# Context of a gated cross-attention layer turned by transposing DMA and joined from 16-bit planes, against turned by TensorE

## The chip, the cores and the metric

One Trainium2 chip, one of its cores. The metric is the device time of one launch in microseconds (us).

## The reference

32 batches; x is (32, 100, 512), the context (32, 361, 512), all float32. Cut to what matters:

```python
# attention with 16 heads of 32, 64 features per head
q = heads(layernorm(x), Wq, bq);  k = heads(ctx, Wk, bk);  v = heads(ctx, Wv, bv)
q_prime = relu(einsum('bhnd,fd->bhnf', q, Wqf))
k_prime = relu(einsum('bhnd,fd->bhnf', k, Wkf)) * mask[:, None, :, None]
kv  = einsum('bhnf,bhne->bhfe', k_prime, v)
qkv = einsum('bhmf,bhfe->bhme', q_prime, kv)
out = qkv / (einsum('bhmf,bhf->bhm', q_prime, sum(k_prime, 2))[..., None] + 1e-8)
x = x + tanh(g_xattn[0]) * (merge(out) @ Wo.T + bo)
# feed-forward with 8-bit activations and ternary weights (w_gv 4096 x 512, w_out 512 x 2048)
x = x + tanh(g_ffn[0]) * ffn(layernorm(x))
```

## The kernel before, in words

Two stages follow each other on one core. The **attention stage** runs over 8 groups of 4 batches (`NG`, `GB`); the **feed-forward stage** runs over 25 tiles of 128 rows. Each engine has its own program, written out by hand, and engines meet at semaphores alone; the order of the calls in each engine's `group` function is the order of its work. A batch's turn on TensorE is called a slot here. Groups have modes: "sum" for the first two (batches 0 to 7), "gv" for the next four, "out" and "last" for the rest.

Every float32 operand of the large products is split into a high and a low part, so `split_matmul` (L1260) issues three matmuls for one. That needs the context with its 512 features on the partitions. `ctxT` holds it, high and low part, in two buffers by batch parity; `ctx_nat` holds the rows as they lie in memory, in two buffers.

A slot of batch b in the kernel before, by engine:

- **TensorE** (`group`, L1413): in the first slot of a group a transpose of one batch of normalised x ahead of each of the four `keys` (L1387); after the keys, 8 transposes of the context of batch b+1 (tiles 0 and 1, `transpose_ctx`, L1333), `mapped_keys` (feature map of the keys) for tiles 0 and 1 (64 matmuls of 32 rows, L1409), `kv(b-1)` (L1353, 96 matmuls), `mapped_keys` for tile 2, `attend(b-1)` (L1372), then `values` (L1394) for three tiles, with four more context transposes after the first. The first slot of a group ends with the q projection and its feature map (L1496).
- **ScalarE** (`group`, L782): four copies of keys with bias (L796), the high part of the context in three pieces between other work (`hi_ctx`, L685), the lower half of the feature maps (`kmap_lower_out`, L709), `kv_copy`, `denominators` (L714), and either three `magnitudes` (sums of absolute weights, groups 0 and 1) or one `ternary_bf16` (L734).
- **VectorE** (`group`, L1089): `reciprocals` and `attn_rows` of batch b-2, the low part in three pieces (`lo_ctx`, L941), the upper half of the feature maps (`kmap_upper_out`, L997), `ternary` (L1001), the three values with mask and bias (L1155). `row_statistics` of the next group's x stand at the end of slot 1, `normalize` at the end of slot 2.
- **POOL** (`group`, L639): `masked_bias_and_ones` (L588): the masked bias once the values of the batch before are out, the ones once its kv is done.
- **SP** issues nearly all DMAs (`group`, L502): in each slot weight loads (`load_w`, L398), the context two batches ahead (`load_ctx`, L377), the attention rows (`store_attn`, L392), and from group 2 on the turned ternary weights (`store_w`, L423: wait for the ternary values, two transposing DMAs, wait for both, store, wait for the store).

Eight banks of PSUM are handed out in rings. `T_RING` (L257) has two banks for transposes of x and of the context; `M_RING` (L263) has four for keys, feature maps, Wo in group 1, values, q and its map; kv and attend have two more. `wait_emptied` (L290) makes TensorE wait for the eviction of the job that held a bank before. `kmap` has 5 tiles of 1024 columns: tiles 0 and 1 of the keys are double-buffered, tile 2 is not (`kmap_tile`, L349).

```python
                            elif turns:
                                transpose_ctx(g, mode, r + 1, 0)
                                transpose_ctx(g, mode, r + 1, 1)
...
                            if not opening:
                                pe.wait_ge(kt_ok, (b + 1) * KC)
                                mapped_keys(g, r, (0, 1))
                                kv(b - 1)
                                mapped_keys(g, r, (2,))
```

## Time and profile before

| | |
|---|---|
| Runs shown | 1267.87, 1268.2 and 1273.37 us; median 1268.2 |
| Profiled execution | 1267.5 us |
| Its span in the profile | 1265.8 us, 29193 instructions |
| Busy, share of the span | TensorE 98%, its weight loads 77%, VectorE 60%, ScalarE 44%, POOL 20% |
| HBM | 79.83 MB read, 19.40 MB written |

The span runs from the first to the last instruction of the one execution that was profiled. In the rows below PE is TensorE, PEld its weight loads, DVE is VectorE, ACT is ScalarE, POOL is GpSimd, SP is SyncE and SPq its DMA queue; L12 is line 12 of the kernel. `m_banks` and `bank` are PSUM. Many matmuls are in flight at once, so the duration of one is longer than the time by which it moves the next: the chain of waits tells the latter.

### The profile page before, as it was taken

The page shows a single profiled execution, that of the slowest core. Times are in us where ns is not written, and L with a number is a line of the kernel's source. Part 1 is how long each engine was busy: PE and PEld are TensorE (multiplying, and loading weights), DVE is VectorE, ACT ScalarE, POOL GpSimd, SP SyncE. Part 2 cuts the span into 40 slices and gives each one's busy share as a digit, 9 for nine tenths or more (in the row PEclk, how much of TensorE's full clock was granted, in tenths as well). Part 3 has the DMA queues.
Part 4 walks back from the last instruction along what each step waited for, and adds up shares of the span by engine and source line. Part 5 has one row for each costly group of instructions (what it writes and reads, how often), then busy time and mean ns, then how long its engine had stood idle before and what let it go on. Part 6 is the DMA issues. An engine that isn't in the chain of part 4 may idle for free.

```text
span 1265.8 us, 29193 instructions
## 1 busy us (share of the span) xinstructions
PE 1236.0 (98%) x12580; PEld 977.0 (77%) x12580; DVE 760.4 (60%) x1327; ACT 550.6 (44%) x958; POOL 251.8 (20%) x208
## 2 busy tenths in 40 slices
PE   7999999999999999999999999999998999999987
PEld 6898989989888898998889899888854555555543
DVE  5255526645653663565357346535689888888874
ACT  4445454443434344343433434444354455454542
POOL 1011102000110110010011001001224344443431
PEclk9999999999999999999999999999999999999999
DMA  6234414332222333222333322252445444344423
GB/s 184 90 118 144 128 48 143 95 91 65 65 81 76 89 101 90 64 66 75 80 79 109 95 58 72 73 173 57 129 148 118 119 103 124 95 113 116 105 50 84
DMA packets 181034, 123.80 MB, mean 98 GB/s; under 512 B 121826, under 2 KB 146954, under 8 KB 180778
## 3 DMA queue, kind: packets, MB, share of 16 engines
q1 hardware_dynamic: 180682, 121.87, 35.1%
q8 instruction: 100, 1.64, 0.5%
q14 instruction: 28, 0.23, 0.1%
q10 hardware_dynamic: 224, 0.07, 0.0%
HBM read 79.83 MB, written 19.40 MB: 78 GB/s over the span
## 4 chain that ended last, share of the span: by engine, by line
PE 91%; DVE 5%; DMA 1%; issue 1%; POOL 1%; ACT 1%; SPq 0%; ACTq 0%; DVEq 0%
PE m_banks L1263 16%; PE m_banks L1265 15%; PE m_banks L1264 15%; PE m_banks L1523 7%; PE bank L1367 7%; PE m_banks L1409 7%; PE bank L1560 5%; PE bank L1523 3%; PE bank L1342 3%; PE m_banks L1496 2%; PE bank L1382 2%; PE bank L1263 1%; PE bank L1265 1%; PE bank L1264 1%; DVE u L1067 1%
## 5 line engine op out<-in xcount | busy, mean ns | idle before, releaser
L796 ACT ACTIVATE kT_qT<-m_banks,bias_col 128x361 f32<-128x361 f32 x128 | 71.8, 564 | 239.0 <-PE m_banks L1265 239.0
L1263 PE MATMUL m_banks<-ctxT_hi,wkT_hi 128*128 128x362 f32 x512 | 172.0, 336 | 0.3 <-issue 0.3
L1155 DVE SCALAR_TENSOR_TENSOR vones<-m_banks,maskT,bv_masked 128x512 f32<-128x512 f32 (+1 forms) x96 | 72.0, 750 | 163.7 <-PE m_banks L1265 162.0
L1264 PE MATMUL m_banks<-ctxT_lo,wkT_hi 128*128 128x362 f32 x512 | 168.2, 329 | 0.0
L1265 PE MATMUL m_banks<-ctxT_hi,wkT_lo 128*128 128x362 f32 x512 | 167.8, 328 | 0.0
L946 DVE TENSOR_TENSOR ctxT_lo<-bank,ctxT_hi 128x512 fp32r<-128x512 f32 (+1 forms) x95 | 62.8, 661 | 171.7 <-ACT ctxT_hi L691 171.5
L1263 PE MATMUL m_banks<-wvT_hi,ctxT_hi 128*128 128x512 f32 (+1 forms) x384 | 157.8, 411 | 0.0
L595 POOL TENSOR_TENSOR bv_masked<-bv_bc,maskT 128x1536 f32<-128x1536 f32 x32 | 89.8, 2808 | 330.3 <-DVE vones L1155 325.1
L1265 PE MATMUL m_banks<-wvT_hi,ctxT_lo 128*128 128x512 f32 (+1 forms) x384 | 151.2, 394 | 0.0
L1264 PE MATMUL m_banks<-wvT_lo,ctxT_hi 128*128 128x512 f32 (+1 forms) x384 | 150.8, 393 | 0.0
L1523 PE MATMUL m_banks<-wgvT,hT 128*128 128x512 bf16 x560 | 128.7, 379 | 9.8 <-DVE u L1067 9.7
L1523 PEld LDWEIGHTS m_banks<-wgvT,hT 128*128 128x128 bf16 x560 | 53.9, 98 | 77.4 <-DVE u L1067 13.2
L999 DVE TENSOR_SCALAR kmap<-m_banks 128x512 f32<-128x512 f32 (+1 forms) x96 | 63.4, 688 | 77.3 <-PE m_banks L1409 76.9
L1263 PEld LDWEIGHTS m_banks<-ctxT_hi,wkT_hi 128*128 128x128 f32 x512 | 96.3, 188 | 6.6 <-issue 5.5
L1264 PEld LDWEIGHTS m_banks<-ctxT_lo,wkT_hi 128*128 128x128 f32 x512 | 96.9, 189 | 0.7
L1265 PEld LDWEIGHTS m_banks<-ctxT_hi,wkT_lo 128*128 128x128 f32 x512 | 96.6, 189 | 0.0
L1367 PE MATMUL bank<-vones,kmap 128*64 128x33 f32 (+1 forms) x3072 | 95.8, 223 | 0.4 <-DVE vones L1155 0.4
L1409 PE MATMUL m_banks<-fmap_k,kT_qT 32*128 32x64 f32 (+1 forms) x3072 | 95.4, 268 | 0.8 <-DVE kmap L999 0.8
L1560 PE MATMUL bank<-woutT,uT 128*128 128x512 bf16 x400 | 90.5, 380 | 4.6 <-DMA uT<-uq 3.1
L1367 PEld LDWEIGHTS bank<-vones,kmap 128*64 128x64 f32 (+1 forms) x3072 | 92.2, 138 | 3.0 <-issue 0.9
L599 POOL COPY vones<-maskT 128x48 f32<-128x48 f32 x32 | 8.8, 275 | 426.7 <-PE bank L1367 426.7
L1409 PEld LDWEIGHTS m_banks<-fmap_k,kT_qT 32*128 32x128 f32 (+1 forms) x3072 | 86.6, 180 | 7.8 <-ACT kT_qT L796 5.0
(148 smaller groups left out, 2197.3 us busy)
## 6 DMA issues: line engine op xcount, KB each, us to landing
w_stage<-in_L_ffn_w_gv SPq DMA_DIRECT2D x32, 512.0 KB, 4.0
ctx_nat<-in_ctx SPq DMA_DIRECT2D x31, 512.0 KB, 5.0
w_stage<-in_L_ffn_w_out SPq DMA_DIRECT2D x16, 512.0 KB, 4.3
ctx_nat<-in_ctx SPq DMA_DIRECT2D x32, 210.0 KB, 5.3
attn_scratch<-attn_sb SPq DMA_DIRECT2D x32, 200.0 KB, 3.9
attn_in<-attn_scratch SPq DMA_DIRECT2D x25, 256.0 KB, 3.1
x_in<-in_x SPq DMA_DIRECT2D x25, 256.0 KB, 3.5
out_dram<-o_sb SPq DMA_DIRECT2D x25, 256.0 KB, 2.3
```

The costliest lines, as they stand in the source:

```text
L595: pool.tensor_tensor(bv_masked[:], bv_bc[:].rearrange("p (o h) -> p o h", o=1).to_broadcast((P, NT, H)), mask_of(b, H), ALU.mult).then_inc ...
L796: nc.scalar.activation(kT[:, c, :], m_bank(("kt", r, c))[:, 0:SK], ACT.Identity, bias=bias_col[:, 1, c:c + 1]).then_inc(kt_ok, 1)
L946: nc.vector.tensor_tensor(lo, t_bank(mode, ("ctx", r, j))[:].rearrange("p (c t) -> p c t", c=KC)[:, :, 0:n], hi.bitcast(F32), ALU.subtract ...
L999: nc.vector.tensor_scalar(kmap_half(b, j, 1), kmap_banks(j, 1), 0.0, None, ALU.max).then_inc(kmap_upper, 1)
L1155: nc.vector.scalar_tensor_tensor(value_columns(j, n), m_bank(("v", r, j))[0:n, :].rearrange("p (h e) -> p h e", e=HD), maskT[0:n, j, b:b + ...
L1263: nc.tensor.matmul(out_, lh, rh, start=(k == 0), stop=False)
L1264: nc.tensor.matmul(out_, lh, rl, start=False, stop=False)
L1265: last = nc.tensor.matmul(out_, ll, rh, start=False, stop=(k == len(steps) - 1))
L1367: last = nc.tensor.matmul(kv_bank(b)[q * FD:(q + 1) * FD, p * HV:(p + 1) * HV], kmap[0:n, kmap_tile(b, j), f0:f0 + FD], vones[0:n, j, h * ...
L1409: last = nc.tensor.matmul(dst[k][0:n, cols], kT[rows, c, t0:t0 + n], fmap_k[rows, :], start=True, stop=True)
L1523: last = nc.tensor.matmul(gv_pair(n)[w][:], hT[:, t % 2, c, :], wgvT[j // 2][:, c, 2 * w + j % 2, :], start=(c == 0), stop=(c == KC - 1))
L1560: last = nc.tensor.matmul(out_bank(t)[:], uT[:, t % 2, k, :], woutT[:, k, :], start=(k == 0), stop=(k == HC - 1))
```

## The change

- **Turning.** SP's `load_ctx` goes. `turn_ctx(b)` issues one transposing DMA from memory: 368 rows of the context, read as 1024 words of 16 bits each, land with the word index on the partitions (128 x 8 x 368). `part_planes(b)` then copies on chip, in four DMAs of 64 partitions, the even and the odd words into two planes: the lower and upper 16 bits of each feature.
- **Joining.** POOL (`lower_halves`) and ScalarE (`upper_halves`) write the two planes into alternate 16-bit words of `ctx_bits`, which is then the float32 context with features on the partitions. ScalarE makes its high part in one operation of 4 x 361 columns, VectorE its low part in one more (`hi_ctx`, `lo_ctx`).
- **Space.** The two planes and the turned words lie in `ctx_nat`, the joined context in tiles 0 and 1 of `kmap`; the feature maps use tiles 2 to 4 alone, so kv of the batch before comes ahead of the first maps on TensorE.
- **Banks.** The values move to the two T banks, x transposes to the M banks.
- **Weights.** `store_w` is cut in two: `turn_w` issues the transposing DMAs in the batch's slot, `store_w` stores them in the next slot; SP no longer waits for the store there.
- **Normalisation.** `row_statistics` and `normalize` move from the ends of slots 1 and 2 to slots 2 and 3, behind the attention rows.
- Batch 0 is still turned by TensorE.

The diff, cut:

```diff
+                    def turn_ctx(b):
+
+                        if b >= 2:
+                            sp.wait_ge(planes_ld, (b - 1) * 64)
+                        row = min(b * SK, B * SK - SKX)
+                        sp.dma_start(turned_ctx, ctx_rows[row:row + SKX, :], transpose=True).then_inc(ctx_turned, 16)
+
+                    def part_planes(b):
+
+                        sp.wait_ge(ctx_turned, b * 16)
...
+                            sp.wait_ge(upper_ok, b - 1)
+                            sp.wait_ge(lower_ok, b - 1)
+                        skip = b * SK - min(b * SK, B * SK - SKX)
+                        for w in range(2):
+                            for i in range(2):
+                                sp.dma_start(planes[i * P // 2:(i + 1) * P // 2, w, :, 0:SK],
+                                             turned_ctx[w:P:2, i:2 * KC:2, skip:skip + SK]).then_inc(planes_ld, 16)
...
                         for r in range(GB):
+                            b = g * GB + r
+                            if b + 1 < B:
+                                part_planes(b + 1)
+                            if b > SUM_GROUPS * GB:
+                                store_w(b - SUM_GROUPS * GB - 1)
                             if r == 1 and mode != "last":
                                 load_x(g + 1)
                             load_w(g, mode, r)
-                            if r < 2:
-                                load_ctx(g, r + 2)
-                            elif mode != "last":
-                                load_ctx(g + 1, r - 2)
...
                             if b >= 2:
                                 store_attn(b - 2)
+                            if b + 2 < B:
+                                turn_ctx(b + 2)
...
                             if mode != "sum":
-                                store_w(g, mode, r)
-
-                                sp.wait_ge(w_st, ((g - SUM_GROUPS) * GB + r + 1) * 16)
+                                turn_w(b - SUM_GROUPS * GB)
...
+                        if 0 < b < B - 1:
+                            lower_halves(b + 1)
                         if b:
                             pool.wait_ge(kv_mm, b)
...
+                    def lower_halves(n):
+
+                        pool.wait_ge(planes_ld, n * 64)
+                        if n >= 2:
+                            pool.wait_ge(ctx_lo, NT + n - 1)
+                        pool.tensor_copy(halves[:, :, 0:SK, 0], planes[:, 0, :, 0:SK]).then_inc(lower_ok, 1)
...
+                        nc.scalar.activation(halves[:, :, 0:SK, 1], planes[:, 1, :, 0:SK], ACT.Copy).then_inc(upper_ok, 1)
...
+                        nc.scalar.activation(ctxT[n % 2][0][:, :, 0:SK], ctx_bits[:, :, 0:SK], ACT.Copy).then_inc(ctx_hi, 1)
...
-                                if turns:
-                                    hi_ctx(g, mode, r + 1, 0)
+                                kv_copy(b - 1)
                                 for j in range(NT - 1):
                                     kmap_lower_out(b, j)
-                                if turns:
-                                    hi_ctx(g, mode, r + 1, 1)
-                                kv_copy(b - 1)
-                                kmap_lower_out(b, NT - 1)
                                 denominators(b - 1)
...
+                                if turns:
+                                    upper_halves(b + 1)
+                                kmap_lower_out(b, NT - 1)
+                                if turns:
+                                    hi_ctx(b + 1)
...
+                        nc.vector.tensor_tensor(lo, ctx_bits[:, :, 0:SK], hi.bitcast(F32), ALU.subtract).then_inc(ctx_lo, 1)
...
+                            if r == 2 and mode != "last":
+                                row_statistics(g + 1)
+                            if r == 3 and mode != "last":
+                                normalize(g + 1)
...
+                                if not opening and j == 0:
+                                    dve.wait_ge(kmap_mm, 2 * b + 2)
+                                    kmap_upper_out(b, NT - 1)
+                                    if turns and t < 0:
+                                        lo_ctx(b + 1)
...
-                            pe.wait_ge(ctx_lo, (b + 1) * NT)
+                            pe.wait_ge(ctx_lo, NT + b)
...
-                            elif turns:
-                                transpose_ctx(g, mode, r + 1, 0)
-                                transpose_ctx(g, mode, r + 1, 1)
                             else:
-                                project(1)
-                            if not opening:
+                                if b == B - 1:
+                                    t_take(g, ("wo", r, 0))
+                                    project(1)
+                                kv(b - 1)
                                 pe.wait_ge(kt_ok, (b + 1) * KC)
                                 mapped_keys(g, r, (0, 1))
-                                kv(b - 1)
-                                mapped_keys(g, r, (2,))
...
                             for j in range(NT):
...
                                 values(g, r, j)
...
-                                elif j == 0 and turns:
-                                    transpose_ctx(g, mode, r + 1, 2)
+                                elif j == 0:
...
+                                    mapped_keys(g, r, (2,))
```

## Rows read from the trace of the kernel before

**Rows 1.** The page: busy us, share of the span, instructions
```profile
PE 1236.0 (98%) x12580; PEld 977.0 (77%) x12580; DVE 760.4 (60%) x1327; ACT 550.6 (44%) x958; POOL 251.8 (20%) x208
```

**Rows 2.** Windows: stretch, length, busy us by engine, granted clock, DMA share, GB/s
```profile
390.93:415.35 24.42, 24.42 (x321) 22.12 (x321) 6.82 (x10) 9.85 (x19) 0.27 (x1) 1.00 0.08 19
...
62.00:896.00 834.00, 834.00 (x10303) 745.16 (x10302) 437.31 (x621) 348.38 (x667) 104.75 (x72) 1.00 0.32 91
```

**Rows 3.** The chain in time order, one plain slot, and two pieces of others
```profile
32.62 0.44 PE bank L1342 x4
...
399.16 0.87 PE bank L1342 x8
400.03 1.94 PE m_banks L1409 x64
401.97 2.92 PE bank L1367 x96
404.90 0.90 PE m_banks L1409 x32
405.80 0.85 PE bank L1382 x32
406.64 0.43 PE m_banks L1263
407.07 0.23 PE m_banks L1264
...
409.63 0.36 PE bank L1342 x4
```

**Rows 4.** The context transposes' line: duration of one, min/median/max
```profile
L1342 PE MATMUL bank<-ident,ctx_nat x380: 251/272/477, 4.8 to 883.0; 128*128 128x128 f32 x128, 105*128 105x105 f32 x62
```

**Rows 5.** Timeline and groups of ScalarE
```profile
L739 ACT ACTIVATE ternb<-w_stage 128x1024 bf16<-128x1024 f32 x24 | 25.4, 1058 | 1.4 <-DVE w_stage L1009 0.8
...
L746 ACT ACTIVATE aT_hi<-attn_in 128x512 fp32r<-128x512 f32 x25 | 15.7, 628 | 43.1 <-PE bank L1265 43.1
...
406.71 2.03 ACT L721 ACTIVATE recip<-bank 32x400 f32<-32x400 f32 x4 [0.25 <-PE bank L1382]
```

**Rows 6.** Groups, lines and timeline of VectorE
```profile
L946 DVE TENSOR_TENSOR ctxT_lo<-bank,ctxT_hi 128x512 fp32r<-128x512 f32 x64 | 44.3, 692 | 160.9 <-ACT ctxT_hi L691 160.7
...
L946 DVE TENSOR_TENSOR ctxT_lo<-bank,ctxT_hi 128x420 fp32r<-128x420 f32 x31 | 18.5, 595 | 10.8 <-ACT ctxT_hi L691 10.8
...
L1047 DVE SCALAR_TENSOR_TENSOR h<-x,mv,wn_bc x25: 740/962/1685, 884.6 to 1221.0; 128x512 f32<-128x512 f32 x25
...
L972 DVE TENSOR_SCALAR x_nat<-x_nat,x_mv,x_rstd x32: 535/536/2982, 17.8 to 779.1; 100x512 f32<-100x512 f32 x32
...
440.67 4.35 DVE L972 TENSOR_SCALAR x_nat<-x_nat,x_mv,x_rstd 100x512 f32<-100x512 f32 x4
```

**Rows 7.** Groups and timeline of POOL
```profile
L595 POOL TENSOR_TENSOR bv_masked<-bv_bc,maskT 128x1536 f32<-128x1536 f32 x32 | 89.8, 2808 | 330.3 <-DVE vones L1155 325.1 <-DVE maskT L940 5.3
...
L660 POOL TENSOR_SCALAR uround<-u,us 128x1024 f32<-128x1024 f32 x50 | 55.5, 1123 | 159.5 <-DVE us L1086 159.5
...
404.97 0.27 POOL L599 COPY vones<-maskT 128x48 f32<-128x48 f32 x1 [22.66 <-PE bank L1367]
```

**Rows 8.** DMA issues: KB of each, median us from issue to landing
```profile
ctx_nat<-in_ctx SPq DMA_DIRECT2D x31, 512.0 KB, 5.0
...
ctx_nat<-in_ctx SPq DMA_DIRECT2D x32, 210.0 KB, 5.3
attn_scratch<-attn_sb SPq DMA_DIRECT2D x32, 200.0 KB, 3.9
...
uT<-uq SPq DMA_TRANSPOSE x50, 3.2
...
w_tile<-ternb SPq DMA_TRANSPOSE x48, 2.5
...
417.14 0.47 SPq L385 DMA_DIRECT2D ctx_nat<-in_ctx  x1
```

**Rows 9.** What the DMA queue of SP waited for: us in total, times, longest
```profile
SPq L407 <- ACT ternb L731: 171.7, 15, 32.0
```

More of the change, by code:

```diff
@@ L21 @@
 BF16 = mybir.dt.bfloat16
+U16 = mybir.dt.uint16
 ALU = mybir.AluOpType
@@ L181, in wo_bank @@
             def wo_bank(t):
-                return m_bank(("wo", GB - 2, 0)) if t == 0 else bank[WO]
+                return bank[WO]
             def out_bank(t):
@@ L201, in flamingo_gated_layer @@
             first_ld = [sem(f"first_ld{j}") for j in range(NT)]
-            ctx_ld = [sem(f"ctx_ld{i}") for i in range(2)]
+            ctx_turned, planes_ld, upper_ok, lower_ok = (sem(n) for n in ("ctx_turned", "planes_ld", "upper_ok", "lower_ok"))
             w_ld = [sem(f"w_ld{i}") for i in range(2)]
@@ L246, in turned @@
                 return (t // 2 + 1) * 16 * parts
-            def t_ring(last=False):
-                ring = [("x", 0, r) for r in range(GB)]
-                for r in range(GB):
-                    ring += [("ctx", r + 1, j) for j in range(NT) if not (last and r == GB - 1)]
-                return ring
-            T_RING = {"sum": t_ring(), "gv": t_ring(), "out": t_ring(), "last": t_ring(last=True)}
+            T_RING = []
+            for r in range(GB):
+                T_RING += [("wo", r, 0)] + [("v", r, j) for j in range(NT)]
             def modes(g):
@@ L264, in flamingo_gated_layer @@
             for r in range(GB):
-                M_RING += [("kt", r, c) for c in range(KC)] + [("kmap", r, i) for i in range(2 * HPC)]
-                M_RING += [("wo", r, 0)] + [("v", r, j) for j in range(NT)]
+                for c in range(KC):
+                    M_RING += ([("x", 0, c)] if r == 0 else []) + [("kt", r, c)]
+                M_RING += [("kmap", r, i) for i in range(2 * HPC)]
                 M_RING += [("qt", 0, c) for c in range(KC)] if r == 0 else []
                 M_RING += [("qmap", 0, p) for p in range(NP)] if r == 0 else []
-            assert not len(T_RING["sum"]) % 2 and not len(T_RING["gv"]) % 2 and not len(M_RING) % 4
+            assert not len(T_RING) % 2 and not len(M_RING) % 4
             EMPTIED = {
-                "ctx": lambda g, r, i: (ctx_lo, (g * GB + r) * NT + i + 1),
                 "x": lambda g, r, i: (x_lo, g * GB + i + 1),
@@ L280, in flamingo_gated_layer, with t_bank, start_bank, x_bank @@
             }
-            def t_bank(mode, job):
-                if mode == "start":
-                    return bank[T_BANKS[job[2]] if job[2] < 2 else M_BANKS[-1]]
-                return bank[T_BANKS[T_RING[mode].index(job) % 2]]
+            def t_bank(job):
+                return bank[T_BANKS[T_RING.index(job) % 2]]
             def m_bank(job):
                 return bank[M_BANKS[M_RING.index(job) % 4]]
+            def start_bank(j):
+                return bank[T_BANKS[j] if j < 2 else M_BANKS[-1]]
+            def x_bank(g, c):
+                return bank[T_BANKS[(c + 1) // 2 % 2]] if g == 0 else m_bank(("x", 0, c))
             def wait_emptied(pe, ring, nb, g, job):
                 n = ring.index(job) - nb
-                if ring[n][0] == "wo" and n >= 0 and g == NG - 1 and ring[n][1] == GB - 2:
-                    pe.wait_ge(ln, 1)
+                while n >= 0 and g == 0 and ring[n][0] == "x":
+                    n -= nb
+                if n >= 0 and ring[n][0] == "wo" and g == NG - 1 and ring[n][1] >= GB - 2:
+                    pe.wait_ge(ln, (ring[n][1] - (GB - 2)) * LN_STEPS + 1)
                     return
@@ L1123, in group @@
                                 dve.wait_ge(bv_ld, 16)
-                            elif turns:
-                                lo_ctx(g, mode, r + 1, 0)
                             t = b - (B - 2)
-                            for j in range(NT if opening else 0, NT):
-                                if t == 1 and j == 2:
-                                    residual_norm(1)
-                                dve.wait_ge(kmap_mm, 2 * b + 1 + j // 2)
-                                kmap_upper_out(b, j)
-                                if j == 1 and turns and not (first and r == 0):
-                                    lo_ctx(g, mode, r + 1, 1)
+                            if not opening:
+                                dve.wait_ge(kmap_mm, 2 * b + 1)
+                                for j in range(NT - 1):
+                                    kmap_upper_out(b, j)
+                            if t == 1:
+                                residual_norm(1)
                             if g == SUM_GROUPS and r == 0:
@@ L1171, in group @@
                                 scale_bias()
-                            if r == 1 and mode != "last":
-                                row_statistics(g + 1)
-                            if r == 2 and mode != "last":
-                                normalize(g + 1)
                     def weight_statistics():
```

203 lines of the change are left out of this document (102 added, 101 removed).

## The prediction

> **What bounds the kernel now.** I read the page's busy shares first. TensorE is busy for 98% of the span, no other engine for more than 60% [rows 1]. The windows then say where the 2% lies: from 62 to 896 us, the 30 batches after the opening, TensorE has no idle time at all and the granted clock is 1.00, its 2.4 GHz level, while VectorE works 52%, ScalarE 42% and the DMA engines 32% of it [rows 2]. So in that stretch a microsecond less on TensorE is a microsecond less of the whole, as long as nothing else becomes late. After 896 us it idles now and then.
>
> The window of one plain batch is 24.42 us long [rows 2], and the chain of waits through it gives the price of each step [rows 3]: keys up to 399.16 (8.2), eight context transposes 0.87, feature maps of two tiles 1.94, kv 2.92, map of the third tile 0.90, attend 0.85, then the values with four more transposes, 0.36, between them. The same group shows a small cost of changing shape: the first full matmul after attend's 64-row ones takes 0.43, its neighbours 0.23 to 0.24.
>
> **The change, part by part.**
>
> *Transposes leave TensorE.* The twelve context transposes of batches 1 to 31 go, 372 in all; those of batch 0 stay. The profile's own duration for one is 272 ns [rows 4], which would make 101 us. But they are pipelined: in the chain eight take 0.87, 109 ns each. I take the chain: 0.87 + 0.36 = 1.23 us in each of 30 slots, and in the opening 3 x 0.44 = 1.3 us [rows 3].
> The Trainium skill, in "TensorE: Matmul & The Clock Gate", Part 4: PE-mode transpose, gives about 275 ns for one transpose in a kernel. By it the kernel would end near 1167 us; the duration agrees with [rows 4], the chain does not let it count as a price.
>
> *TensorE's new order.* It was keys, transposes, map of tiles 0 and 1, kv, map of tile 2, attend, values. It becomes keys, kv, map of 0 and 1, attend, value 0, map of tile 2, values 1 and 2. The maps no longer come right behind the last key copy; kv (2.92) covers that now. The map of tile 2 stands between full matmuls, so there is one more way back to them: +0.2 [rows 3]. The way into kv straight from the keys isn't in the trace; between 0 and another 0.2, I take 0.05, since the ways into the 32-row and 64-row jobs show nothing like the 0.2 of the way out. A plain slot becomes 24.42 - 1.23 + 0.25 = 23.45 us.
>
> *x transposes through the four m banks.* They now share a ring with the key banks. The third needs the first to be evicted, two key projections (over 4 us) later; that needs one ScalarE and one VectorE operation of under 0.7 us each. The fourth needs the second, which waits for a reciprocal of 2.64 on VectorE and still has 4 us. I cost this at nothing.
>
> *ScalarE's part.* It loses three high-part copies (0.60, 0.61, 0.53) and gains the upper halves and one joint high part, 4 x 361 = 1444 columns each. From 512 columns in 628 ns and 1024 in 1058 [rows 5], 0.84 ns a column: 1.41 us each. A 16-bit input with strided 16-bit output isn't in the trace; bounds 1.4 (the bf16 output of the 1024-column row costs nothing extra) and 2.8, I take 1.41. Its total rises by 1.1 us a slot, on an engine that is 42% busy; only the order matters. Counted from a slot's first key matmul: kv ends at 11.1, its copy (0.77) at 12.1; maps end at 13.1, two evictions (1.09) at 14.3; denominators (2.03) to 16.4; upper halves to 17.8; third map evicted (0.60) at 18.5; high part at 20.0.
>
> *VectorE's part.* Three low parts (0.69, 0.69, 0.60) become one of 1444 columns with both inputs in SBUF. By the two shapes of [rows 6], 692 ns for 512 and 595 for 420, that is 1.7 us; the product of two SBUF tensors has a least time of 740 ns for 512, no worse than with a PSUM input. So it ends at 21.8, and the next keys want it at 23.45: 1.6 us to spare. Queued behind this wait on VectorE is the eviction of values 1, whose bank nobody wants before the next slot. Without the cover, each microsecond beyond 1.6 costs 30 us. Row statistics and normalisation move behind the attention rows of the next slots, where VectorE otherwise waits for the maps (5 us to 13 us of the slot); the longer of the two takes 4.35 and fits [rows 6]. Cost nothing.
>
> *POOL's part.* One 16-bit copy of 1444 columns a batch, between the masked bias and the ones. By 1123 ns for 1024 columns of a one-input operation it is 1.6 us, by 2808 for 1536 of a two-input one 2.6 [rows 7]; nothing there has 16-bit words, so I reckon with 2.6. POOL is idle for over 20 us of a slot (22.66 before the ones). The ones behind it are wanted a slot later.
>
> *Kmap single-buffered.* kv of the batch before now runs ahead of the maps, so nothing waits for it. Cost nothing.
>
> *SP's queue.* The plain loads go; in come one transposing DMA of 368 x 1024 16-bit words (754 KB) and four copies of 185 KB on chip. Call their times from issue to landing L1 and L2. A transpose of 131 KB lands after 2.5 us and one of 262 KB after 3.2 [rows 8]: L1 = 2.5 + 0.7 x 4.75 = 5.8 us, if a source in HBM is no slower than one in SBUF, which no row shows. L2: issues of 0.47 each, and for 200 KB in short runs 3.9 us to landing; one behind the other is 15.6, overlapped 5.3; I take 6, since DMA engines are busy 32% of the time. Against this SP no longer sits out the 2.6 us of each weight store. The two steps depend on each other, so L1 + L2 = 11.8 must fit in a slot of 23.45, and does. The tightest place are the slots of batches 1 to 7, where SP sits behind the magnitudes before it can issue the third weight load (171.7 us of such waits before [rows 9]), and the turn of the context is queued behind that. There the first magnitude (1.06) ends at 21.1, SP issues a load and a store, the turn starts at 22.0; the high part of the next slot needs the joined halves at 42.0, and POOL wants 2.6 for them. That leaves 17.4 for L1 + L2: 5.6 to spare.
> The stores of turned weights come one slot later, with their wait long over. The last two are in time for the down weights, which are loaded as before and used more than 20 us later.
>
> **Sum.** 30 x (1.23 - 0.25) = 29.4; + 1.3 in the opening; - 0.3 for the last batch, which had no transposes but gets the new order. That is 30.4 us. The profiled execution took 1267.5 (span 1265.8 and 1.7 around it), so 1237.1. It is 0.7 under the median of the runs shown, so against that the same sum gives 1237.8.
>
> **The rivals.**
>
> *A. The join is late by a little.* Either the 16-bit copies run at twice my price, or the low part collides with POOL. That such collisions exist is in [rows 6]: normalising 512 columns takes 536 ns as a rule and 2982 at most, in the stretches where POOL makes the masked bias. If the low part waits out a POOL copy of 2.6, it is 1.0 late; 15 such slots cost 15 us: 1252. Against it: POOL's copy is due early in the slot, the low part at its end. By the first magnitudes' slots alone, L1 + L2 = 19 costs 7 x 1.6 = 11 us: 1248. Range 1246 to 1262.
> The Trainium skill, in "SBUF — State Buffer", Who interferes with whom, says that a VectorE instruction with two inputs in SBUF contends with a GpSimd instruction that reads SBUF. It would make A's collision certain wherever the two meet.
>
> *B. The gain is given back in the early slots.* If the four half-width copies do not overlap (L2 = 15.6), a slot of batches 1 to 7 takes L1 + L2 + 6.1 = 27.5 instead of 23.45: 7 x 4.05 = 28 us, time 1265, no change. For it: each has a fixed share of its 3.9 us that could repeat. Against: the two plain loads of a batch, issued 0.5 us apart, both land after about 5 us [rows 8].
>
> *C. The two-step transfer paces every slot, slower than before.* One mechanism: SP can't turn batch b+2 before the planes of b+1 have landed, nor part it before it is turned, so no slot can be shorter than L1 + L2. From L1 + L2 = 22.6 on the early slots alone (7 x 5.2 = 36 us) make it over 0.5% slower; at 27 (a turn from HBM three times as slow as estimated, copies 10) the early slots cost 7 x 9.6 = 67 and 22 others 3.6 each, 79: 1383. For it: no row shows a transposing DMA from HBM, and SP would sit in a wait with attention stores behind it. Against: it needs nearly twice the estimate, and the transposes of before move 131 KB in short bursts.
>
> *D. The transposes count with their full duration:* 1167. The chain speaks against it.
>
> **How the numbers follow.** Forecast 0.70 (1229 to 1246: with no cost of shape changes 1229, with 1.6 us of spare time overdrawn by 0.3 in all slots 1246); A 0.12; B 0.05; C 0.12; D 0.01. The range 1229 to 1262 takes in the forecast and A, 0.82. About 0.5%, 6 us, is what a measurement of this kernel can tell from no change. Faster by more: forecast, A and D, 0.83; within: B, 0.05; slower: C, 0.12.
>
> **What would show it.** Right: no context transposes after the opening; plain slots of about 23.4 us with TensorE still without idle time; low part ended over 1 us before the next keys; L1 under 8 and L2 under 8 us. A: TensorE idle ahead of the first key matmul, released by VectorE's low part. B: the same, only before 250 us, and released through the halves by a DMA. C: the same in every slot, with SP waiting for its own transfers. I am wrong too if the stage after 896 us, where VectorE and not TensorE often ends the wait, takes more than it took.

## The result, and the profile after

The changed kernel takes 1265.94 us (median of 20 runs, 1259.56 to 1272.4), the kernel before 1273.42 in the same comparison (20 runs, 1267.87 to 1280.11): ratio 0.994, 95% interval 0.9925 to 0.9955. So 7.5 us were gained where about 30 were forecast. The profiled execution of the changed kernel is the slowest of its 20 (1272.4 us), that of the kernel before is as fast as its fastest (1267.5). I therefore take mechanisms from the profiles and sizes of whole kernels from the medians.

The page of the changed kernel: span, TensorE's busy time, DMA slices, queues, the groups of the join, and the issues of the two-step transfer.

```profile
span 1270.2 us, 28564 instructions
...
PE 1222.1 (96%) x12208; PEld 948.4 (75%) x12208; DVE 732.1 (58%) x1265; ACT 595.3 (47%) x927; POOL 307.5 (24%) x239
...
q1 hardware_dynamic: 294514, 145.24, 58.7%
q8 instruction: 97, 1.59, 0.6%
...
L639 POOL COPY kmap<-ctx_nat 128x1444 uint16<-128x1444 uint16 x31 | 56.7, 1828 | 234.8 <-DMA ctx_nat<-ctx_nat 234.8
...
ctx_nat<-ctx_nat SPq DMA_DIRECT2D x124, 180.5 KB, 6.1
...
ctx_nat<-in_ctx SPq DMA_TRANSPOSE x31, 7.7
```

TensorE is busy 13.9 us less than in [rows 1], but the span did not shrink by that, so it now waits. The q8 row is new to the argument: 97 packets that carry instructions, among 294,514 packets of SP's queue. The windows say where TensorE waits; their columns are those of [rows 2]:

```profile
62.00:171.00 109.00, 100.81 (x1259) 88.15 (x1258) 48.58 (x65) 55.16 (x93) 19.98 (x13) 0.97 0.74 148
171.00:284.00 113.00, 106.53 (x1309) 92.70 (x1308) 48.69 (x76) 57.25 (x97) 17.29 (x12) 0.95 0.62 115
284.00:395.00 111.00, 111.00 (x1347) 97.37 (x1346) 57.41 (x78) 50.04 (x80) 20.70 (x14) 1.00 0.66 111
395.00:896.00 501.00, 498.37 (x6050) 437.13 (x6049) 253.56 (x344) 230.63 (x370) 100.27 (x64) 1.00 0.67 115
```

Where [rows 2] had no idle time and a DMA share of 0.32, there are now 8.2 idle us before 171, 6.5 from there to 284, and a granted clock of 0.97 and 0.95 in the two; the DMA share is 0.62 to 0.74. From 284 on almost nothing is lost. An undisturbed plain slot has the order and, within 0.1 us, the length that were forecast. In the chain in time order:

```profile
414.19 2.92 PE bank L1414 x96
417.11 1.94 PE m_banks L1456 x64
419.06 0.85 PE bank L1429 x32
419.91 0.43 PE bank L1318
...
422.88 0.90 PE m_banks L1456 x32
423.78 0.43 PE bank L1318
```

kv comes right behind the keys, without a cost of its own, and the second way back from 32-row to full matmuls costs 0.43 instead of 0.24, as reckoned from [rows 3].

Slot lengths, from the first key matmul of one slot to that of the next, tell the rest (us, from the profiled executions):

| slots | before | after | turn first | paced | planes held |
|---|---|---|---|---|---|
| opening and slot 0, up to the first key matmul of slot 1 | 54.43 | 58.60 | 59.66 | 58.87 | 57.89 |
| 2 | 24.41 | 25.70 | 23.33 | 23.96 | 23.33 |
| 4 | 38.33 | 45.77 | 37.90 | 37.95 | 38.02 |
| 6 | 24.78 | 30.37 | 23.72 | 23.72 | 23.72 |
| 8 | 38.18 | 41.65 | 38.17 | 38.40 | 38.90 |
| 10 | 24.41 | 23.33 | 23.33 | 23.33 | 23.33 |
| 12 | 37.95 | 36.89 | 36.89 | 36.89 | 36.89 |
| 13 | 24.52 | 23.42 | 23.42 | 23.42 | 28.07 |
| 16 | 37.95 | 37.71 | 39.70 | 36.89 | 42.25 |
| sum of 1 to 30 | 834.26 | 831.50 | 808.61 | 804.74 | 866.99 |

(The last three columns are experiments, below.) The loss of the changed kernel sits in slots 2 to 8, plus a few us in single later ones. Two kinds of wait make it. The first is the two-step transfer that comes late. The chain through slot 3:

```profile
108.35 0.51 SPq L419
...
108.90 10.20 DMA ctx_nat<-in_ctx
...
121.46 6.10 DMA ctx_nat<-ctx_nat
127.56 0.05 issue
127.62 1.86 POOL kmap L639
...
129.97 1.41 ACT ctxT_hi L747
131.38 1.04 ACT ternb L785 x2
132.42 0.02 issue
132.43 4.33 DMA w_stage<-in_L_ffn_w_gv
```

SP issues the turn at 108.90, behind the attention store, and the planes have landed at 127.56: 18.7 us for both, where the prediction had 11.8 and room for 17.4. The high part comes late, TensorE waits 1.10 us for the low part at 132.03 (2.11 us at 106.01 a slot earlier), and the magnitudes stand behind the high part on ScalarE, so that SP's next weight load is late too. One slot earlier the chain shows what came late first:

```profile
71.61 12.28 DMA w_stage<-in_L_ffn_w_gv
...
83.92 1.16 ACT ternb L785 x2
...
85.51 7.93 DMA ctx_nat<-in_ctx
...
95.44 7.12 DMA ctx_nat<-ctx_nat
```

The weights for the first magnitude of slot 1 (which starts at 58.60) were issued behind the planes and took 12.28 us to land; so the magnitude began 25.3 us into the slot and the turn 26.9, where the prediction had 20.0 and 22.0.

The second kind of wait has no releaser at all. Same view, in slot 6:

```profile
217.12 0.24 PE bank L1318
217.36 3.86 issue
221.22 0.59 PE bank L1319
221.81 0.43 PE bank L1320
```

TensorE stands for 3.86 us in the middle of one product, all of whose operands are in place, and then runs full matmuls at 0.43 us each, which took 0.24 just before, until 226. The same happens at 149.24 (2.94 us) and 272.06 (2.61). In each case one q8 packet of 16384 bytes ends 1.35 to 1.44 us before TensorE goes on.

### The profile page after: what moved, and what is told of

Read it like the earlier page. It is cut to its first block, busy times and chain, and to the rows that moved or that the text cites. A ratio compares the mean times of both kernels' runs of the same rounds, so it can differ in the third digit from the quotient of the medians.

```text
span 1270.2 us, 28564 instructions
## 1 busy us (share of the span) xinstructions
PE 1222.1 (96%) x12208; PEld 948.4 (75%) x12208; DVE 732.1 (58%) x1265; ACT 595.3 (47%) x927; POOL 307.5 (24%) x239
## 3 DMA queue, kind: packets, MB, share of 16 engines
q1 hardware_dynamic: 294514, 145.24, 58.7%
## 4 chain that ended last, share of the span: by engine, by line
PE 83%; DVE 5%; DMA 5%; issue 2%; ACT 2%; POOL 1%; SPq 1%; ACTq 0%; DVEq 0%
PE bank L1318 9%; PE m_banks L1318 8%; PE bank L1319 8%; PE bank L1320 8%; PE m_banks L1319 8%; PE m_banks L1320 8%; PE m_banks L1567 8%; PE bank L1414 7%; PE m_banks L1456 6%; PE bank L1604 5%; PE bank L1567 3%; DMA ctx_nat<-in_ctx 2%; PE bank L1429 2%; PE m_banks L1539 2%; DMA w_stage<-in_L_ffn_w_gv 1%
## 5 line engine op out<-in xcount | busy, mean ns | idle before, releaser
L1318 PE MATMUL bank<-wvT_hi,ctxT_hi 128*128 128x512 f32 (+1 forms) x384 | 161.2, 420 | 1.2 <-DVE xT_lo L1035 1.0
L1319 PE MATMUL bank<-wvT_lo,ctxT_hi 128*128 128x512 f32 (+1 forms) x384 | 153.4, 399 | 3.9 <-issue 3.9
L1320 PE MATMUL bank<-wvT_hi,ctxT_lo 128*128 128x512 f32 (+1 forms) x384 | 153.4, 400 | 0.0
L1209 DVE SCALAR_TENSOR_TENSOR vones<-bank,maskT,bv_masked 128x512 f32<-128x512 f32 (+1 forms) x96 | 71.5, 747 | 83.8 <-PE bank L1320 79.5
L639 POOL COPY kmap<-ctx_nat 128x1444 uint16<-128x1444 uint16 x31 | 56.7, 1828 | 234.8 <-DMA ctx_nat<-ctx_nat 234.8
L702 POOL TENSOR_SCALAR uround<-u,us 128x1024 f32<-128x1024 f32 x50 | 55.3, 1119 | 161.2 <-DVE us L1143 161.2
## 6 DMA issues: line engine op xcount, KB each, us to landing
ctx_nat<-ctx_nat SPq DMA_DIRECT2D x124, 180.5 KB, 6.1
```

What stands on the lines that cost most here:

```text
L639: pool.tensor_copy(halves[:, :, 0:SK, 0], planes[:, 0, :, 0:SK]).then_inc(lower_ok, 1)
L1209: nc.vector.scalar_tensor_tensor(value_columns(j, n), t_bank(("v", r, j))[0:n, :].rearrange("p (h e) -> p h e", e=HD), maskT[0:n, j, b:b + ...
L1318: nc.tensor.matmul(out_, lh, rh, start=(k == 0), stop=False)
L1319: nc.tensor.matmul(out_, lh, rl, start=False, stop=False)
L1320: last = nc.tensor.matmul(out_, ll, rh, start=False, stop=(k == len(steps) - 1))
```

## Theories

**T1, fetch.** The instruction packets of q8 share the DMA engines with SP's packets. Where SP's burst lies before or beside the small matmuls, the packet with TensorE's next instructions is late; TensorE stands, and the clock falls behind the stall. From the page, 24,416 instructions (12,208 matmuls and as many weight loads) to 97 packets make 252 to a packet. The small matmuls of kv, maps and attend are 192, each with a weight load, in 6.2 us, which is a packet's worth each 4 us; the keys are 50 with their loads in 8.2 us, a packet's worth each 20 us. **T2, chain.** What costs is only that turn and planes come late in the slots with magnitudes, groups 0 and 1.

## The experiments

**Turn first** (e1_turn_first). In slots 0 to 7 the turn no longer stands behind loads that wait for magnitudes.

```diff
+                            if mode == "sum":
+                                if b >= 2:
+                                    store_attn(b - 2)
+                                turn_ctx(b + 2)
                             load_w(g, mode, r)
...
-                            if b + 2 < B:
+                            if b + 2 < B and mode != "sum":
                                 turn_ctx(b + 2)
```

> Edit: the changed kernel, but in the eight slots of batches 0 to 7 SP issues the attention store and the turn of the context ahead of the weight loads that wait for the magnitudes. Theory T2 (the two-step chain is late in the early slots): the waits of TensorE for the low part (2.1 us at 106, 1.1 us at 132) and for x go, slots 2 to 4 fall back to 23.7 and 38, and the time drops by 8 to 12 us, to about 1255. Theory T1 (instruction fetches starve when SP's packets fill the DMA engines in the dense stretch of a slot): the turn and the planes only change place; 'issue' gaps of 2 to 4 us with a clock of 0.5 behind them stay or move to other slots, and the time changes by less than 4 us either way.

Measured: 1248.95 us (1246.97 to 1252.4), ratio 0.9798 (0.9769 to 0.9827). More than T2 promised, and T1 was wrong that the gaps would stay: both the waits at 106 and 132 and the three gaps of about 3 us are gone; three of 0.36 to 1.19 us are left, in slots 16, 24 and 30. The planes' packets, which in the changed kernel ran from 141.45 to 147.45 and 209.68 to 215.65 (8.3 and 7.0 us into slots 4 and 6), now run from 130.62 and 192.00, 0.6 and 0.3 us into them. So the two theories are linked: the late chain pushes the bursts into the small matmuls.

**Whole rows** (e2_whole_rows). The planes in rows of 736 bytes instead of 722.

```diff
-                                sp.dma_start(planes[i * P // 2:(i + 1) * P // 2, w, :, 0:SK],
-                                             turned_ctx[w:P:2, i:2 * KC:2, skip:skip + SK]).then_inc(planes_ld, 16)
+                                sp.dma_start(planes[i * P // 2:(i + 1) * P // 2, w, :, :],
+                                             turned_ctx[w:P:2, i:2 * KC:2, :]).then_inc(planes_ld, 16)
```

> Edit: the changed kernel, but the planes are copied in whole rows of 736 bytes instead of 722, and the halves are read at the offset. T1: if 722-byte packets take 93 to 100 ns for their odd length, whole rows take 40 to 60 ns, the engines are full for 3 to 4 us instead of 7, the issue gaps become fewer or shorter, and the time drops by 3 to 10 us; if a packet's time stays above 85 ns the gaps and the time stay within 2 us. T2: the planes land up to 3 us earlier, which takes 3 us of waits at 106 and 132 away and nothing behind 200 us.

Measured: 1262.2 us (1258.93 to 1265.39), ratio 0.9896 (0.9866 to 0.9926), 3.7 us under the changed kernel. A packet takes 82 ns instead of 93 (medians of 31,744), no halving: the odd length was a small part of the price, and the case that T1 had expected did not come. The waits at 106 and 132 went, the gaps stayed at the same places, shorter (1.11, 1.90 and 1.57 us in slots 4, 6 and 8), new ones of 1.50 and 0.98 came in slots 11 and 22, and that of slot 24 grew from 0.92 to 1.36.

**Added copies, two places** (e3_copies_dense, e4_copies_keys). The kernel before, with four copies of the planes' shape per slot that nobody reads, in 20 slots; the first version is shown, the second waits for `v_mm` of the second value tile instead:

```diff
+                            if 9 <= b < B - 3:
+                                sp.wait_ge(kt_mm, (b + 1) * KC)
+                                dummy_planes(b)
```

> Edit: the kernel before, plus four copies a batch of the planes' shape (SBUF to SBUF, 722-byte rows, nobody reads them) in the slots of batches 9 to 28, issued when the last key projection of the slot is done, so in the stretch of small matmuls. T1: issue gaps of TensorE of 1 to 4 us appear in some of these 20 slots, the granted clock falls behind them, and the time rises by 10 to 60 us. T2 (only what waits for the chain is late): no gap, the time stays within 0.5% of the kernel before.

> Edit: the kernel before, plus the same four copies a batch as in the run before, but issued near the end of each slot, so that they run beside the key projections of the next. T1: an instruction fetch covers more time there, few or no gaps, under 4 us more than the kernel before, and clearly less than with the copies in the dense stretch. T2: no difference to the kernel before.

Measured: 1307.95 us beside the small matmuls, ratio 1.0259 (1.0226 to 1.0292), and 1296.12 at the slot's end, ratio 1.0159 (1.0124 to 1.0194). The first shows nine gaps of 0.8 to 3.2 us in those slots, though nobody waits for the copies: T2 is out as the only cause. (One more, of 1.97 us in slot 1, lies ahead of all the copies; the first stall version below, also made from the kernel before, has the same one, so that kernel can have it too.) The second was meant to be harmless and was not: SP, held to the end of the slot, sent the plain context load and the weight load behind the copies, and these now ran beside the small matmuls, with gaps of 1.1 to 2.0 us in six slots and one of 0.50. The cost was 21 us against the kernel before beside it, where T1 had expected under 4. It is not the planes' shape that costs, but whatever fills the engines at that time.

**Planes held** (e6_planes_held). The cleanest test: the version with the turn first, nothing added, only the planes of slots 9 to 28 held back by about 6 us.

```diff
                         sp.wait_ge(ctx_turned, b * 16)
+                        if 10 <= b < B - 2:
+                            sp.wait_ge(kt_mm, (b - 1) * KC + 3)
```

> Edit: the version with the turn first (1249 us), but in the slots of batches 9 to 28 SP holds the copies of the planes until the third key projection of the slot is done, about 6 us into it. They then move beside the small matmuls and still land before the join wants them. T1: issue gaps of 1 to 4 us in 5 or more of the 20 slots, with a granted clock of about 0.5 behind each, and 15 to 40 us more than 1249. T2: the chain stays in time, no gaps, 1249 within 4 us; a late join would show as a wait for the low part ahead of the first key matmul.

Measured: 1309.53 us (1305.62 to 1312.69), 60 us above the turn first. Rows of its chain in slot 9, and of its DMA view from 290.2 to 292.2 us:

```profile
287.88 1.94 PE m_banks L1462 x64
289.83 0.50 PE bank L1435 x14
290.32 3.21 issue
293.54 1.26 PE bank L1435 x18
294.79 0.72 PE bank L1324
295.52 0.43 PE bank L1325
```

```profile
q1 hardware_dynamic: 621, 0.53, 110.1%
q8 instruction: 1, 0.02, 5.8%
```

SP's queue has all 16 engines full (110%) while the one instruction packet passes; attend stops after 14 of its 32 matmuls and goes on 1.42 us after that packet has ended. There are 16 such gaps in the 20 slots, of 0.5 to 3.3 us, and two waits for data (0.61 and 1.86 us ahead of values), behind weight loads of 12.7 and 11.2 us on whose values VectorE works first: late transfers, though not of turn and planes. T1 holds, but 60 us is more than the 15 to 40 that it expected.

Over seven profiles (the changed kernel, the five versions above, and turn first with whole rows together), between slots 1 and 30, all 57 gaps over 0.3 us that no engine released ended 1.2 to 1.8 us after the end of a q8 packet. In all fourteen profiles there are 63, with the same bounds.

Counting instructions tells what they are. The trace of the changed kernel has 24,840 records of TensorE, some 420 more than matmuls and weight loads: 256 for each of the 97 packets. For every one of the 63 gaps, the number of records ahead of it leaves 193 when divided by 256. So all gaps lie at a seam between two packets and none elsewhere, whatever the version. The count also shows the queuing. At the first gap of the changed kernel 3009 records lie ahead, which is 11 x 256 + 193, and 11 packets have landed when TensorE goes on; so a packet is wanted at the seam of its own number. In the kernel before it begins about when TensorE passes the seam ahead of that one (median 0.3 us behind it, at most 2.4, packets 2 to 80). In the version with held planes it begins up to 7.6 us behind it, and in the 3 us before it begins, SP's packets fill all 16 engines: their share is 1.06 to 1.22 at all its 17 gaps, and 1.03 to 1.32 at the seven of the changed kernel.

**What a stall costs** (e5_stall, e8_stall_keys). The kernel before, with TensorE held in slots 9, 13, 17, 21 and 25 by a product on POOL; no DMA is added. Once ahead of kv, once ahead of the second key projection:

```diff
+                                if b in STALLS:
+                                    pe.wait_ge(stall_ok, STALLS.index(b) + 1)
                                 kv(b - 1)
```

> Edit: the kernel before, with TensorE held ahead of kv in five slots (batches 9, 13, 17, 21, 25) until an added 1536-element product on POOL is done; no DMA is added. This measures what a stall costs. T1: each slot becomes longer by the stall (about 2 us) and by another 2 us or so, since some ten of the full matmuls that follow run at 0.43 instead of 0.23 us with a clock near 0.5: 15 to 25 us in all. Rival: a stall costs its own length, 8 to 12 us in all, and the low clock comes only with DMA traffic.

> Edit: the kernel before with the same product on POOL holding TensorE in the same five slots, but ahead of the second key projection, among full matmuls, instead of ahead of kv. With the stall ahead of kv a slot cost 7.55 us for a stall of 2.92. If the clock falls after any stall of this length, each slot costs again 7 to 8 us. Rival: what counts is that the stall is followed by the small matmuls of kv, maps and attend, which do not bring the clock back; then a stall among full matmuls costs 2.9 us plus about 2, some 25 us in all.

Measured: 1314.81 us (ratio 1.0317, 1.0286 to 1.0348) and 1297.64 us (ratio 1.0178, 1.0141 to 1.0215). Windows of the first from 300 to 318, and its chain:

```profile
300.00:306.00 6.00, 6.00 (x116) 5.94 (x116) 0.00 (x0) 0.66 (x2) 0.27 (x1) 0.50 0.01 3
306.00:312.00 6.00, 6.00 (x67) 4.89 (x62) 2.04 (x3) 3.63 (x6) 0.00 (x0) 0.68 0.00 0
312.00:318.00 6.00, 6.00 (x30) 4.73 (x29) 2.10 (x3) 0.52 (x1) 0.00 (x0) 1.00 0.38 87
```

```profile
297.13 2.76 POOL wo_nat L601
299.89 0.04 issue
299.94 5.34 PE bank L1373 x96
305.27 1.62 PE m_banks L1415 x32
306.89 1.54 PE bank L1388 x32
```

And the chain of the second, around its first stall:

```profile
283.04 2.76 POOL wo_nat L601
285.80 0.04 issue
285.84 0.43 PE m_banks L1269
...
290.47 0.17 PE m_banks L1271
...
296.43 2.92 PE bank L1373 x96
```

The stall is 2.92 us in the one and 2.89 in the other. Ahead of kv a slot grows from 24.52 to 32.07: the clock is at its lower level (0.50) through kv, map and attend, which take 5.34, 1.62 and 1.54 instead of 2.92, 0.90 and 0.85 [rows 3]: 4.6 us on top. Among full matmuls it grows to 29.15: 1.7 us on top, the clock is back before kv. So the rival of the first expectation is out: no DMA traffic is needed for the low clock. Its size was wrong too: 15 to 25 us in all were expected and 41 measured (against 1273.7 of the kernel before beside it), as 2 us on top was under half of the 4.6. (The profile also has the gap in slot 1.) The rival of the second came true: some 25 us were forecast and 23.5 measured, so the place decides over the price.

**Both edits, and pacing** (v_both, v_paced, e7_paced_odd_rows, e9_paced_alone). Pacing is one wait: from batch 8 on the turn is held until the first value tile is done, behind the small matmuls.

```diff
                             if b + 2 < B and mode != "sum":
+                                sp.wait_ge(v_mm, b * NT + 1)
                                 turn_ctx(b + 2)
```

> Edit: the two changes before together, the turn ahead of the weight loads in the first eight slots and whole rows of 736 bytes. Both theories: no wait of TensorE for the low part; T1 expects that the bursts of the planes, 5.1 us instead of 6.0, lie in the keys of the first slots and that the fetch gaps from batch 1 to 30 sum to less than the 2.9 us of the version with the turn first, so 1244 to 1249 us. T2 expects nothing from the whole rows once the chain is in time: 1249 within 2 us.

> Edit: as the run before, and from batch 8 on SP holds the turn of the context until the first value tile is done, so that its 754 KB move behind the dense stretch of small matmuls. T1: no issue gap in the dense stretches from batch 9 on except where planes and loads still reach into them, up to 3 us less; but the planes of the next slot start later and push the weight load into the dense stretch, which can cost as much: 1242 to 1252 us. T2: the turn lands about 8 us later, still ahead of the next slot, no change within 2 us; over 1255 if the join is late.

> Edit: the paced version (1246 us) with rows of 722 bytes again, so the turn first plus the pacing alone. If the whole rows did part of the work, gaps come back in the dense stretches and the time is 1249 to 1253; if only the place of the bursts counts, it has no gap from batch 1 to 30, slots of 23.3 to 23.6 and 36.9, and 1244 to 1248 us.

> Edit: the changed kernel plus the pacing of the turn from batch 8 on, with the slots of batches 0 to 7 left as they are. T1 with a late chain as its trigger: slots 2 to 8 lose the same 17 to 20 us as in the changed kernel (waits at 106 and 132, gaps of 3 us with the clock at 0.5 in slots 4 and 6), behind them none: 1260 to 1264 us. Rival: the late chain does not depend on the early slots, and pacing alone makes 1250 or less.

| version | us (lowest to highest) | ratio to before (95%) |
|---|---|---|
| turn first and whole rows | 1254.38 (1249.87 to 1256.49) | 0.9839 (0.9812 to 0.9866) |
| the same and pacing | 1246.26 (1239.52 to 1247.66) | 0.9771 (0.9745 to 0.9797) |
| turn first and pacing, 722-byte rows | 1247.51 (1244.21 to 1247.79) | 0.9779 (0.9754 to 0.9804) |
| pacing alone | 1264.58 (1257.21 to 1268.05) | 0.9916 (0.9885 to 0.9946) |

Whole rows on top of the turn first did not help; the time lies outside what either theory expected (T1 1244 to 1249, T2 1249 within 2): its five gaps of 0.37 to 1.50 us sum to 4.9, against 2.5 for the three of the turn first alone. Shorter bursts are no sure remedy: where they meet a fetch is chance. The place of the traffic is one: with pacing not one unreleased gap over 0.5 us is left from slot 1 to 30, with either row length, and all 22 slots from 9 on are within 0.1 us of their undisturbed length but for slot 30 of one version (26.52 for 26.14). In time, pacing took 8.1 us from the version with whole rows, and from the turn first alone only 1.4, which the spread of the runs does not tell from nothing: there chance had left three gaps of 2.5 us in all. Windows of slot 13 of the paced version, keys, small matmuls and the rest:

```profile
384.98:393.20 8.22, 8.22 (x52) 8.00 (x50) 0.00 (x0) 2.41 (x5) 0.00 (x0) 1.00 0.18 57
393.20:399.40 6.20, 6.20 (x195) 5.92 (x195) 1.24 (x2) 2.43 (x6) 0.27 (x1) 1.00 0.01 3
399.40:408.40 9.00, 9.00 (x67) 6.90 (x66) 5.26 (x7) 6.55 (x8) 0.00 (x0) 1.00 0.58 100
```

Pacing alone keeps the early losses, as expected (1260 to 1264 us were): slots 4, 6 and 8 take 44.75, 29.85 and 41.72 us, with gaps of 2.58, 3.37 and 2.75. The early loss and the late one are separate, and the early one starts with the late chain.

**The opening** (v_open). The paced version; in batch 0 the third and fourth transpose of x go to the attention banks, and the waits for the copies of x move with them (cut):

```diff
-                return bank[T_BANKS[(c + 1) // 2 % 2]] if g == 0 else m_bank(("x", 0, c))
+                if g == 0:
+                    return bank[T_BANKS[c] if c < 2 else ATTN_BANKS[c - 2]]
+                return m_bank(("x", 0, c))
...
-                                pe.wait_ge(x_lo, 3)
+                                pe.wait_ge(x_lo, 2)
```

> Edit: the paced version (1246 us), but in the opening the third and fourth x transposes go to the two attention banks instead of queueing for the two transpose banks. Theory: the opening's loss against the kernel before comes from the change's own bank plan, value tile 0 waits 0.95 us for the second copy of x and the clock falls behind it; then slot 0 becomes 1.5 to 3 us shorter (49.4 to about 47.5) and the time 1243 to 1245. Rival: the opening is set by the loads and weight setup, and the time moves into the later wait of 1.57 us ahead of the query projections; no change within 1 us.

Measured: 1243.74 us (1240.41 to 1244.59), ratio 0.9754 (0.9728 to 0.9779), the lowest median, 22 us under the changed kernel; its interval overlaps that of the paced version. Slot 0 falls from 49.36 to 47.00 us (other versions with the old banks have 48.40 to 51.07), and the 0.95 us that value tile 0 waited are gone; the wait of 1.57 us ahead of the query projections stays. Its windows from 62 to 284 us, the stretch that lost 14.7 us of TensorE's time in the changed kernel:

```profile
62.00:171.00 109.00, 107.95 (x1334) 94.47 (x1333) 51.82 (x67) 61.39 (x106) 22.02 (x14) 1.00 0.77 169
171.00:284.00 113.00, 112.04 (x1364) 98.30 (x1363) 54.14 (x80) 58.38 (x99) 20.39 (x13) 1.00 0.50 109
```

The clock is 1.00 again, though the DMA share before 171 is higher than in the changed kernel (0.77 for 0.74). Not the amount of traffic costs, but its place.

## Why the prediction was wrong

**Right: the slot.** 23.45 us for a plain slot; measured 23.33 to 23.63. The small matmuls keep their times, kv behind the keys costs nothing, one more way back costs 0.2. Over slots 1 to 30 the forecast was 29.4 us (30 x 0.98); the paced version gains 29.5 (834.26 less 804.74). No context transpose counted with its 272 ns, so rival D is out. (Its 1167 also left out the 7.8 us that the prediction's sum takes for the new order.)

**Right or near: the single prices.** High part 1.41 us, as predicted; low part 1.66 for 1.7; POOL's copy 1.83 for 2.6; the upper halves 1.85 for 1.41, inside their bounds. Nowhere after 284 us did TensorE wait for the low part, and all 31 low parts took 1.65 to 1.67 us, so the collision with POOL that rival A feared did not come.

**Wrong: what a DMA takes was made of landing times alone.** The sentence that failed is the one that put L2 at 6 us "since DMA engines are busy 32% of the time", and all the reasoning that treats SP's transfers as free as long as they land in time. Two errors are in it.

First the times. The turn takes 7.7 us (for 5.8) at the median, the planes 8.9 (for 6) from first issue to last landing, and this used up the room of 17.4 that the prediction had worked out: 17.0 in slot 1, 18.7 in the next. And the turn did not start at 22.0 us of the slot but at 26.9 and 26.5, since the prediction took the weights of the first magnitude as landed. So the high part began 46.4 us after the start of slot 1 instead of 42.0; 1.6 of these 4.4 were to spare, and TensorE waited 2.11. Either error alone would have fitted in slot 1. This is what rivals A and B feared for the early slots (L1 + L2 too long), and the waits that it makes are small: 2.11, 1.10 and 1.36 us, the last ahead of a transpose of x.

Second, the kind of cost: full DMA engines delay TensorE's own instructions. No rival had that.

**The size of it.** Against the best version, slots 1 to 30 of the changed kernel take 26.3 us more (831.50 less 805.21), 21.0 of it in slots 1 to 8. Of these 21, the waits of TensorE for data beyond those of the best version are 3.5 (5.0 less 1.5 of the same kind there), the three gaps 9.4, and the rest, some 8 us, is the low clock behind them, by subtraction; the windows show 0.97 and 0.95 and the added stalls show that such a clock comes from a stall alone. All of this is the profiled execution of the changed kernel, 6.5 us above its median; between the medians lie 22.2 us, so a typical execution loses somewhat less.

**Wrong, smaller: the opening.** Forecast 1.3 us less, measured nearly 3 more. Up to the first key matmul of slot 1, the five profiled executions of kernels with the old opening take 54.43 to 57.35 (mean 56.4), the eight with the changed one 57.89 to 60.88 (mean 59.2). I had costed the x transposes' new banks at nothing by looking at groups 1 to 7, and not looked at batch 0, where value tile 0 now queues behind the third copy of x. With the banks changed (the last version) it is 56.57: the loss is gone, but the gain of 1.3 is not there either.

**Wrong, smaller: the base.** The sum was made against the profiled execution, 1267.5, which is 5.9 us under the median of the 20 runs. With the median, the same sum gives 1273.4 - 30.4 = 1243.0. The best version measures 1243.74, but it has four more edits, so this says what the change can give and not that the forecast held.

The time of 1265.9 lies beside rival B's 1265 (chance 0.05). That is luck for the most part: B's place was right, but its condition was not met (the copies overlap, 8.9 us for its 15.6), and of its mechanism, slots paced by the transfer, only a few us were there. Rival C did not come: from slot 9 on a slot is never held by turn and planes.

The Trainium skill, in "Runtime: NRT & Kernel Launch", Instruction fetch mechanics, says that instructions come in 16 KiB blocks of 256 by a DMA queue and that crossing a block is mostly hidden. Size and count agree (16384 bytes, 256 records to a packet). Hidden it was in the profiled execution of the kernel before, between 62 and 896 us, and in the paced version with whole rows; under a burst it cost up to 3.9 us, and there the measurement decides.

## What to carry to other kernels

Before moving work to the DMA engines, ask not only whether a transfer lands in time but what it runs beside: a burst that fills all 16 engines belongs beside long matmuls, and out of the way of stretches that eat many small instructions; one semaphore wait on the issuing queue does that. An "issue" gap on TensorE with operands in place and an instruction packet ending just before it goes on is this sign; the same remainder by 256 in the count of its instructions ahead of each gap confirms it. Price a stall with what the clock takes behind it: here 2.9 us of stall cost 4.6 among full matmuls and 7.5 ahead of small ones.

## What the runs showed of the hardware that I had not expected

- TensorE goes on 1.2 to 1.8 us after the end of the instruction packet, in all 63 gaps, and all of them lie at a seam of 256 instructions. In the version with held planes such a packet takes 0.9 to 1.5 us while SP's packets fill under 0.3 of the engines, and 1.0 to 2.0 (median 1.6) while they fill over 0.9.
- In that version 7 of the 20 bursts had an instruction packet that began within 0.25 us of the start of the burst's last packet (290.27 to 290.29, 342.83 to 342.96, and so on), and these seven have the seven longest gaps, 2.70 to 3.32 us. When a packet was asked for is not in the trace.
- A packet of 722 bytes between two places of SBUF takes 93 ns in the changed kernel and one of 736 bytes 82 in the version with whole rows (81 to 94 and 73 to 82 over all versions), while packets of 2048 bytes to or from HBM take 84 and of 1024 bytes 47: for these partition-to-partition copies the bytes say little. Four copies of 180.5 KB keep 16 engines full for 6 us.
- A stall of 2.9 us with the DMA engines idle (0.00 and 0.01 busy) brought the granted clock to 0.50. So did a gap of 1.19 us in the version with the turn first (0.50 from 471.3 to 473.0 us).
